# Attention slots reordered, a one-input minimum, and the product with V three steps behind the scores

## The edit

Five things change in the attention steps. The slots of a head come keys first, then query blocks 3, 0, 1, 2 (queries first for the last head), and TensorE waits at a head's start only for what its first products read. The minimum of the two maxima is a reduction over two columns in place of an operation with two inputs. The second rotary product on VectorE comes before the maximum of C. The product with V and its copy run three steps behind the scores in place of two. The value slots are in steps 3 to 6 of a head in place of 1, 4, 5 and 6.

```diff
--- before.py
+++ after.py
@@ -62,14 +62,21 @@
         if h >= 12:
             return None
         return ("r", h // 4 + 1, 2 * (h % 4) + i // 2)
-    j = {1: 0, 4: 1, 5: 2, 6: 3}.get(i)
+    j = {3: 0, 4: 1, 5: 2, 6: 3}.get(i)
     return None if j is None else ("v", h + 1, j)
+
+
+K_FIRST = [("k", 0), ("k", 1), ("k", 2), ("k", 3),
+           ("q", 3), ("q", 0), ("q", 1), ("q", 2)]
+Q_FIRST = [("q", 0), ("q", 1), ("q", 2), ("q", 3),
+           ("k", 0), ("k", 1), ("k", 2), ("k", 3)]
 
 
 def _a_slot(h, i):
     if h >= 15:
         return None
-    return ("q" if i < 4 else "k", h + 1, i % 4)
+    order = Q_FIRST if h == 14 else K_FIRST
+    return (order[i][0], h + 1, order[i][1])
 
 
 def _slot_counts():
@@ -89,6 +96,10 @@
 
 
 SA, SD = _slot_counts()
+
+
+def _all_of(h, *keys):
+    return max(SA[(kind, h, j)] for kind, j in keys)
 
 
 def _rope_index(key):
@@ -414,7 +425,7 @@
                     e.dma_start(idh_sb[:, :], idh_hbm.ap()
                                 ).then_inc(s_idh, 16)
                 if h + 2 < H:
-                    e.wait_ge(s_sa, SA[("k", h, 3)])
+                    e.wait_ge(s_sa, _all_of(h, *K_FIRST))
                     e.wait_ge(s_sd2, SD[("v", h, 3)])
                     whload(h + 2)
                 if h in (0, 4):
@@ -641,8 +652,11 @@
                 if s == 0:
                     e.wait_ge(s_tok, NT)
                 if i == 0:
-                    e.wait_ge(s_ea, SA[("k", h, 3)])
+                    e.wait_ge(s_ea, _all_of(h, ("k", 0), ("k", 1), ("k", 2),
+                                            ("k", 3), ("q", 3)))
                     e.wait_ge(s_qr, 4 * (h + 1))
+                if i == 4:
+                    e.wait_ge(s_ea, _all_of(h, ("q", 1), ("q", 2)))
                 if s > 0:
                     e.wait_ge(s_eA, s)
                 scores(h, 15 - i, 0, 8, 0, s_sA)
@@ -651,20 +665,20 @@
                 if i == 0 and h > 0:
                     e.wait_ge(s_ed, SD[("v", h, 3)])
                 scores(h, 15 - i, 8, 16 - i, 1024, s_sB)
-                if s >= 2:
-                    pv_small(s - 2)
+                if s >= 3:
+                    pv_small(s - 3)
                 if s > 0:
                     e.wait_ge(s_eC, s)
-                if i == 4 and _b_slot(h, 2):
-                    e.wait_ge(s_ed, SD[_b_slot(h, 2)])
-                elif i == 4 and _b_slot(h, 1):
-                    e.wait_ge(s_ed, SD[_b_slot(h, 1)])
+                if i == 4 and _b_slot(h, 3):
+                    e.wait_ge(s_ed, SD[_b_slot(h, 3)])
+                if i == 0:
+                    e.wait_ge(s_ea, SA[("q", h, 0)])
                 scores(h, i, 0, i + 1, 2048, s_sC)
                 if _a_slot(h, i):
                     e.wait_ge(s_ea, SA[_a_slot(h, i)] - 1)
                     slot(_a_slot(h, i), 6)
-                if s >= 2:
-                    pv_big(s - 2)
+                if s >= 3:
+                    pv_big(s - 3)
                 if _b_slot(h, i):
                     e.wait_ge(s_ed, SD[_b_slot(h, i)] - 1)
                     slot(_b_slot(h, i), 5 if i < 4 else 3)
@@ -722,7 +736,7 @@
                     if q == 2 and n >= 1:
                         ln_transpose(n - 1)
                 if n == 0:
-                    for s in (NS - 2, NS - 1):
+                    for s in (NS - 3, NS - 2, NS - 1):
                         pv_small(s)
                         pv_big(s)
             ln_transpose(NT - 1)
@@ -1032,16 +1046,17 @@
                 e.reduce_max(stat[:, x + 1:x + 2], ps[:, 1024:1024 + nb], axis=AX.X,
                              negate=True)
                 e.drain()
-                e.tensor_tensor(stat[:, 4 + s % 2:5 + s % 2],
-                                stat[:, x:x + 1], stat[:, x + 1:x + 2], op=OP.min).then_inc(s_mn, 1)
+                e.tensor_reduce(stat[:, 4 + s % 2:5 + s % 2],
+                                stat[:, x:x + 2], axis=AX.X, op=OP.min
+                                ).then_inc(s_mn, 1)
+                if key and key[0] == "r":
+                    rope_sin(key, bank)
                 e.wait_ge(s_sC, s + 1)
                 e.reduce_max(stat[:, 6 + s % 2:7 + s % 2],
                              ps[:, 2048:2048 + (i + 1) * 128], axis=AX.X,
                              negate=True).then_inc(s_mC, 1)
-                if key and key[0] == "r":
-                    rope_sin(key, bank)
-                if s >= 2:
-                    oevac(s - 2)
+                if s >= 3:
+                    oevac(s - 3)
 
             def ln_evac(n):
                 t = TILES[n]
@@ -1098,6 +1113,7 @@
             for n in range(NT):
                 outadd(n)
                 if n == 0:
+                    oevac(NS - 3)
                     oevac(NS - 2)
                     oevac(NS - 1)
                 outnorm(n)
```

## What the kernel has to compute

```python
x = x + attn(layernorm(x))           # L0_attn_x: (8, 2048, 2048) float32
x = x + ffn(layernorm(x))

def attn(x):                         # 16 heads, 128 plain + 64 rotary columns
    kv = rmsnorm(x @ w_dkv)          # 512 latent columns
    k_nope = (kv @ w_uknope)         # per head 2048 x 128
    v      = (kv @ w_uv)             # per head 2048 x 128
    k_rope = rope(x @ w_ukrope)      # 64 columns, shared by the heads
    q      = rmsnorm(x @ w_dq) @ w_uq
    q_nope, q_rope = q[..., :128], rope(q[..., 128:])
    scores = (q_nope @ k_nope.T + q_rope @ k_rope.T) / sqrt(192)
    attn   = softmax(causal(scores))
    return (attn @ v) @ w_o

def ffn(x):                          # ternary weights, 2048 -> 5632 -> 2048
    return (sigmoid(x @ Q(w1).T) * (x @ Q(w2).T)) @ Q(w3).T
```

## Where the time went without the edit

| what | value |
|---|---|
| time, median of 3 runs | 3,052.83 us (3,040.34 to 3,367.14) |
| the profiled execution: time, and span of its slowest core | 3,033.76 us, 3,032.2 us |
| spans of the 8 cores | 3,006.7 to 3,032.2 us |
| 700 to 800 us: busy PE, DVE, ACT, POOL | 86.59, 76.54, 61.15, 25.12 us |
| 700 to 800 us: granted clock, DMA share | 1.00, 0.85 |
| 900 to 1,000 us: busy PE, DVE, ACT, POOL | 67.08, 56.03, 46.31, 12.30 us |
| 900 to 1,000 us: granted clock, DMA share | 0.90, 0.92 |
| L624 (first products with V): idle before, on the page | 82.9 us, 81.6 of it ended by the DMA into PT |
| L1029, maximum of 1,024 scores | 1,225 ns each |
| L1032, maximum of 128 to 1,024 scores, 450 to 1,000 us | 749 ns each |
| L496, value slot of 16 products, one in the timeline | 1.05 us |
| L400, GpSimd copy of 32 x 2048 rotary queries | 1,884 to 1,888 ns each |

### Its profile

How to read it: one execution, slowest core, us unless ns; L and a number is a source line. 1 busy time by engine, 2 the same in 40 slices (tenths; PEclk the granted TensorE clock), 3 DMA queues, 4 the chain that set the end, 5 groups by cost and what they waited for, 6 DMA issues and landing times.

```text
span 3032.2 us, 47449 instructions; the slowest of 8 cores (3006.7 to 3032.2 us)
## 1 busy us (share of the span) xinstructions
PE 2708.4 (89%) x15810; PEld 1374.0 (45%) x15810; DVE 1740.3 (57%) x2840; ACT 1556.0 (51%) x2082; POOL 352.1 (12%) x470
## 2 busy tenths in 40 slices
PE   3676888888876589969999999999999999999998
PEld 2343555555544345524444444444444444444444
DVE  4453777777755345547777776322377777762221
ACT  1454555565644144437777775333355555553332
POOL 0002222122211011101011000111100000001110
PEclk9888999999989799979999999999999999999999
DMA  9975778888879989968888887766655555555664
GB/s 214 265 214 132 146 148 152 149 148 144 153 138 144 142 261 307 302 212 274 274 272 271 270 259 200 252 211 205 203 200 167 176 181 171 169 183 185 206 209 139
DMA packets 440589, 610.14 MB, mean 201 GB/s; under 512 B 318208, under 2 KB 318208, under 8 KB 432928
## 3 DMA queue, kind: packets, MB, share of 16 engines
q1 hardware_dynamic: 392144, 430.04, 52.4%
q0 software_dynamic: 40144, 147.71, 18.6%
q10 hardware_dynamic: 8064, 29.36, 3.3%
HBM read 513.44 MB, written 37.75 MB: 182 GB/s over the span
## 4 chain that ended last, share of the span: by engine, by line
PE 53%; DMA 2%; ACT 1%; issue 0%; DVE 0%; POOL 0%; DVEq 0%; ACTq 0%; POOLq 0%; SPq 0%
PE ps L1609 33%; PE ps L1642 20%; DMA stg<-w_p 1%; DMA ga<-w_p 1%; ACT stg L1342 0%; ACT ga L1376 0%; DVE wreg L1431 0%; ACT sg L1370 0%; POOL y L1319 0%; DVEq L1538 0%; DVE V L1463 0%; ACT L1342 0%; ACT ps L1357 0%; POOL x_t L1282 0%; DVE U L1456 0%
## 5 line engine op out<-in xcount | busy, mean ns | idle before, releaser
L1342 ACT ACTIVATE stg<-stg,cst,tcol 128x1024 int32<-128x1024 f32 x528 | 627.2, 1234 | 349.2 <-DMA stg<-w_p 346.6
L1431 DVE TENSOR_SCALAR wreg<-stg 128x1024 f16<-128x1024 int32 x528 | 358.0, 690 | 564.5 <-ACT stg L1342 452.2
L1609 PE MATMUL ps<-BBh,wreg 128*128 128x512 f16 x2816 | 641.3, 380 | 25.2 <-DVE wreg L1431 22.2
L1609 PE MATMUL ps<-tb,wreg 128*128 128x512 f16 x2112 | 486.7, 380 | 1.0 <-DVE wreg L1443 0.8
L1609 PEld LDWEIGHTS ps<-BBh,wreg 128*128 128x128 f16 x2816 | 275.9, 98 | 361.3 <-issue 32.7
L1642 PE MATMUL ps<-wreg,h_lo 128*128 128x512 f16 x1792 | 388.1, 379 | 0.0
L1609 PEld LDWEIGHTS ps<-tb,wreg 128*128 128x128 f16 x2112 | 206.9, 98 | 251.9 <-issue 4.6
L824 ACT ACTIVATE P<-ps,stat 128x1024 bf16<-128x1024 f32 x128 | 142.6, 1114 | 281.6 <-DVE stat L1035 281.6
L1642 PEld LDWEIGHTS ps<-wreg,h_lo 128*128 128x128 f16 x1792 | 175.3, 98 | 211.4
L595 PE MATMUL ps<-kn,qn 128*128 128x512 bf16 (+3 forms) x640 | 185.9, 356 | 77.5 <-ACT P L824 42.3
L709 PE MATMUL ps<-wo,ot 128*128 128x512 bf16 x1024 | 229.1, 382 | 6.8 <-ACT ot L848 6.8
(11 more groups left out here) (130 smaller groups left out, 3359.3 us busy)
## 6 DMA issues: line engine op xcount, KB each, us to landing
stg<-w_p SPq DMA_DIRECT2D x528, 512.0 KB, 5.9
ga<-w_p POOLq DMA_DIRECT2D x88, 512.0 KB, 6.0
gb<-w_p SPq DMA_DIRECT2D x45, 512.0 KB, 4.4
ob<-w_p POOLq DMA_DIRECT2D x45, 512.0 KB, 8.7
xs<-x SPq DMA_DIRECT2D x16, 1024.0 KB, 9.3
xo<-x SPq DMA_DIRECT2D x16, 1024.0 KB, 9.5
x_new<-xo SPq DMA_DIRECT2D x16, 1024.0 KB, 6.1
xsl<-x_new POOLq DMA_DIRECT2D x64, 256.0 KB, 13.3
```

The costliest lines, as they stand in the source:

```text
L1342: e.activation(stgi[J % NSTG], stg[J % NSTG][:, :], AF.Relu, bias=cst[:, 2:3], scale=tcol[:, m:m + 1]).then_inc(s_rnd, 1)
L1431: e.tensor_scalar(dst, stgi[J % NSTG], 2.0, -1.0, op0=OP.min, op1=OP.add).then_inc(s_wq, 1)
L1609: ins = e.matmul(o, w[:, kc * 128:(kc + 1) * 128], x[:, :, kc * 128:(kc + 1) * 128], start=(fresh and kc == 0), stop=(kc == 7), skip_group ...
```

## Forecast, written ahead of the run

It took each attention step as bound by a loop of exponential, TensorE refill, two maxima and their minimum, with TensorE's other waits added. The terms summed to 88 us, 62 kept: 2,990 us, range 2,957 to 3,022.

## On the chip

The kernel now needs 2.9% less time.

The changed kernel took 2,959.57 us (median of 4 runs, 2,956.74 to 3,191.3). The ratio to the kernel before is 0.9711, with a 95% interval of 0.9659 to 0.9764: 2.9% faster, 88 us of 3,040.

What follows compares the result with a forecast made beforehand.

Steps and rivals of the forecast that it cites:

- The loop gives part back. I keep 62 us of 88.: Attention steps: VectorE's maxima of 1.23 and 0.75 us still hold TensorE and DMA engines near their limit, leaving 62 of 88 us.
- Key slots first, 25 us: At head starts TensorE waits for the last key copy; at 14 of 15 starts it is now four steps old: about 25 us.
- One-input minimum, 20 us: In the step's loop, the minimum's mean of 319 ns against a median of 160: 128 times 0.16 us, 20 us.
- Product with V later, 35 us: A step more of slack, some 4.7 us, cuts TensorE's waits for the transposed probabilities: 35 of 81.6 us.
- Value slots moved and second rotary product earlier, 8 us: The 4.7 us wait behind the rotary copy mostly goes and 1.05 us of work leaves a full step: about 8 us.
- The end of the attention part: DMA engines, at 0.85 to 0.92, come nearer their limit, above all beside the loads of the output weights.
- The way in which the forecast had the change end slower: Denser transposes saturate the DMA engines; 0.5 us per step, all gains lost: 3,117 us; slower by over 2% had chance 0.02.
- The feed-forward part, forecast as unchanged: The feed-forward part, some 1,900 us of the span, was to stay unchanged.

## Looking back

### Why the prediction was right in its direction and short in its size

**What made the kernel faster.** The attention part is 16 heads of 8 steps each. Three waits of TensorE in its steps went together, and heads 0 to 11 fell from 528.0 to 461.0 us (mean of the cores), 67 of 85 us; each head takes 38.4 us where it took 44. The three waits were for the last key copy, for VectorE's rotary copy and for the transposed probabilities; beside them the minimum no longer holds up the exponentials. TensorE's idle time in these heads fell from 79 to 23 us (core 3). Taken out of the changed kernel one at a time, the product with V three steps behind costs 44 us in these heads, the key slots first cost 31, and the minimum of one input 17.

**The step that failed: "The loop gives part back. I keep 62 us of 88."** The forecast added the waits to 88 us and then took 26 off, for maxima that would hold TensorE once it was early, and for busier DMA engines. The measured ratio of 0.9711 is 88 us of 3,040, and the median of 2,959.57 us lies 30 under the forecast 2,990, at the low edge of the range. In heads 0 to 11 nearly nothing was given back. The waits of TensorE there (core 3) were 24.1 us for the last key copy, 19.2 for the transposes and 8.8 for the rotary copy, and the 96 minima were 17 us too long in all: 69 us in sum, and 66 us were gained on this core, 67 on the mean. In part this is luck: the minima's 17 us are VectorE's, and TensorE's own idle time fell by 56 us. The other 10 us are busy time, some 3 of them because the granted clock no longer fell to 0.50 and some 4 because one step's products now fall later. The forecast had no term for the clock. The maxima do hold the loop: TensorE still waits 21 us there for the first exponential to free its banks, but it did so before as well, 26 us, so this took nothing from the gain. The share of the DMA engines between 400 and 700 us went from 0.81 to 0.89 up to 0.95 to 1.03, and the transposes from 4.6 to 5.3 us; with three steps to land in, nothing waited for them in heads 0 to 11.

**Key slots first, 25 us: right.** The wait went from 28.4 to 2.2 us over the attention part, and putting the old order back cost 31 us in heads 0 to 11, all in the last step of a head (7.1 to 8.5 us in place of 5.1 on core 3). The wait itself was 26.9 us there; behind five of the twelve waits on core 3 the granted clock fell to 0.50 for 3.4 us, and each of these steps took 1.3 us longer than the others.

**One-input minimum, 20 us: right.** The mean fell from 312 to 155 ns, which is 20 us in 128 steps. With the two-input form back, heads 0 to 11 took 17 us more, and one step of each head grew by 1.2 to 1.5 us. The cause was shown: the two-input form, on one column, took up to 1.87 us and ended when GpSimd's copy of 1.89 us ended. By the Trainium skill, SBUF — State Buffer, section "Who interferes with whom", a VectorE instruction with two SBUF inputs contends with a GpSimd instruction that reads SBUF, and a reduction never does on trn2. The trace agrees: the reduction took 155 ns, and at most 157, beside the same copies.

**Product with V later, 35 us: the trace did not hold this number.** Of 81.6 us of waits for the transposes 59.5 stayed, 22 less, and ScalarE got 60 us of waits of its own. Yet with the product two steps behind in the changed kernel heads 0 to 11 took 44 us more, and the third step alone, on the kernel before, gave 12 (with the value slots moved along). In the kernel before TensorE waited only 19 us for the transposes in these heads (core 3). With the third step these waits went, but the wait for the rotary copy grew from 8.8 to 18.3 us and that for the key copy from 24.1 to 26.8, and the granted clock fell to 0.50 in seven stretches of 3.4 us in place of two. In the changed kernel with the product two steps behind, TensorE waited 46 us for the transposes. They landed in 5.2 us (median) there and in 4.6 in the kernel before, and the steps were shorter, 42 us per head in place of 44; which of the two made them late was not tried. The worth of a part was not its wait in the old trace.

**Value slots moved and second rotary product earlier, 8 us: near.** TensorE's wait behind the rotary copy fell from 8.8 to 2.6 us. Between the kernel with the later product alone and the whole change, 7.6 us are left once the order and the minimum are taken off; the rotary product's place was not tried alone, so this share is worked out and not shown.

**The end of the attention part was rightly feared, with a smaller price.** The forecast expected DMA engines nearer their limit beside the loads of the output weights. In heads 12 to 15 the kernel before waited 62.4 us for the transposes (core 3), the changed one 59.5, in stalls of up to 19.5 us; the gain there was 14 us on the mean of the cores, and 4 on core 3. With 12 of the 16 loads of the output weights left out the changed kernel was 36 us faster in these heads and the one before 28, and the transposes landed in 4.6 us in place of 14.5. So the loads bound both kernels there, and took 8 us of a gain of 22. The third step does not help against a stall of 15 us: the buffer P of three steps ago is not yet free either, and the exponential waits in place of the product. By the Trainium skill, DMA: Bandwidth & Descriptors, section "Queues, rings and completion order", a DMA engine takes turns between its queues packet by packet. The landing times agree with transposes and loads taking turns, but no run here changed the packets.

**The way in which the forecast had the change end slower**, denser transposes and exponentials without a free probability buffer, came about in heads 12 to 15 alone (core 3: one such wait in head 12, one in head 14, four in head 15) and cost less than was gained before them.

**The feed-forward part, forecast as unchanged: nearly.** From the last first exponential to the end the changed kernel took 1,988.7 us, before 1,991.3. In the three kernels with one part undone it was 1,997 to 1,999, which no run explains; so their total times stand 9 us above what their attention part accounts for, and the shares above are given by heads.

### What to carry to other kernels

Where several waits stretch the steps of one loop, add them up over the stretch before taking anything off for what may give back: here the sum was 69 us and the gain 66. This was one case, and TensorE's own account was composed otherwise. The parts do not add one by one. The later product alone gave 12 us, and undoing it in the changed kernel cost 44, where its wait had been 19. Look at the granted clock beside a wait: behind a wait of 2.2 us TensorE here ran 3.4 us at half its clock in some heads. One more step of distance covered steady lateness but not a burst of bulk loads on the same DMA engines. Moving or spreading these loads was not tried; leaving 12 of them out gave 36 us. Look at the longest of many equal small instructions, not at their median: here it named a neighbour that held them.

### What the runs showed of the hardware

A VectorE instruction of one column with two inputs took up to 1.87 us in place of 0.16 while GpSimd copied 32 x 2,048 elements in SBUF, and its one-input form 0.153 to 0.157. A transposing DMA of one step's probabilities landed in 4.6 us (median of heads 0 to 11) in the kernel before, at a DMA share of 0.83, in 5.3 in the changed one, at 0.98, and in 14.5 beside 512 KB loads of weights. TensorE's granted clock in the changed kernel was 1.00, its level of 2.4 GHz, from 294 to 755 us. With the old order of slots it fell to 0.50, the level of 1.2 GHz, for 3.4 us behind five of twelve waits of 2.2 to 2.6 us (core 3), and two products of 512 columns took 1.01 us in place of 0.59. From 900 to 1,000 us of the changed kernel, where stalls of up to 19.5 us left it busy for 53 us, it was 0.75, a mean of stretches at 2.4 and at 1.2 GHz. From 1,100 to 1,150 us, with TensorE busy throughout, it was 1.00 again.
